# Layer-1 cross attention: the next weights prepared in eleven single operations over four steps

### Which function is being tuned?

```python
def _L1_xattn_ref(x, y, Wq, bq, Wk, bk, Wv, bv, ...):
    y_main = y[:, :-DCA, :]                       # 4080 rows
    q = _ln((x @ Wq + bq).reshape(b, s1, H, HD), qn_w, qn_b)
    kv = jnp.concatenate([y_main @ Wk + bk, y_main @ Wv + bv], axis=-1)
    kv = kv.reshape(b, s2, H, 2 * HD)
    k = _ln(kv[..., :HD], kn_w, kn_b)             # layer norm of each head's key
    v = kv[..., HD:]
    ctx = _attn(qT, k.transpose(0, 2, 1, 3), v.transpose(0, 2, 1, 3))   # softmax attention
    ...
    return ctx @ Wo + bo

x = x + _L1_xattn_ref(_layernorm(x, axis=-1), ctx_1024, ...)
```

### Which lines change?

The three or two operations that stood together in a part, each followed by a wait for its own end, become eleven parts of one operation each. They are called behind the maxima k = 5 and 7 of step 1 and k = 2, 5 and 7 of steps 2, 3 and 4. Each waits for the operation before it by the count of `chain_w`; the wait for the loaded weights stays in part 0. The two casts to fp32r become maxima over one element. The last part signals `w_ready`.

```diff
--- before.py
+++ after.py
@@ -1326,7 +1326,8 @@
     N, STEPS, LAG = order.chunks, order.steps, order.score_lag
     STACKS, VALUES, SUMS = SPAN + 2, SPAN + 3, 8
     PER = NCH // SPAN
-    PREPARED_AT = (2, 3, 4, 6)
+    PREPARED_AT = [(step, k) for step in (1, 2, 3, 4) for k in (2, 5, 7)][1:]
+    WEIGHT_PARTS = len(PREPARED_AT)
     HALVES = [2 if m % NCH < NCH - 1 else 1 for m in range(N)]
     ADDED = [2 * sum(HALVES[:m]) for m in range(N + 1)]
     with ExitStack() as ctx:
@@ -1716,37 +1717,39 @@
 
             def prepare_weights(g, part):
 
-                done = [11 * g + (0, 3, 6, 9)[part]]
                 par = g % 2
-
-                def then_wait(instruction):
-
-                    done[0] = done[0] + 1
-                    instruction.then_inc(chain_w, 1)
-                    dve.wait_ge(chain_w, done[0])
-
                 if part == 0:
                     dve.wait_ge(w_loaded, 32 * g + 32)
                     if g == 0:
                         dve.wait_ge(bias_rows_ready, 5)
                     at_least(dve, kv_done, NCH * (g - 1))
-                    then_wait(nc.vector.tensor_reduce(mean, keys, AX_X, ALU.add))
-                    then_wait(nc.vector.tensor_reduce(b_mean[:], bias, AX_X, ALU.add))
-                    then_wait(nc.vector.tensor_scalar(w_mean[:], w_mean[:], -1.0 / HD, None, ALU.mult))
+                at_least(dve, chain_w, WEIGHT_PARTS * g + part)
+                if part == 0:
+                    last = nc.vector.tensor_reduce(mean, keys, AX_X, ALU.add)
                 elif part == 1:
-                    then_wait(nc.vector.tensor_scalar(b_mean[:], b_mean[:], -1.0 / HD, None, ALU.mult))
-                    then_wait(nc.vector.tensor_tensor(keys, keys, mean.unsqueeze(3).to_broadcast([P, CC, HG, HD]),
-                                                      ALU.add))
-                    then_wait(nc.vector.tensor_tensor(bias, bias, b_mean[:].unsqueeze(2).to_broadcast([2, HG, HD]),
-                                                      ALU.add))
+                    last = nc.vector.tensor_reduce(b_mean[:], bias, AX_X, ALU.add)
                 elif part == 2:
-                    then_wait(nc.vector.tensor_copy(w_hi[:, par], w_raw[:]))
-                    then_wait(nc.vector.tensor_copy(bk_high[:].bitcast(F32R), bk_raw[:]))
-                    then_wait(nc.vector.tensor_scalar(bk_raw[:], bk_raw[:], of_raw, None, ALU.mult))
+                    last = nc.vector.tensor_scalar(w_mean[:], w_mean[:], -1.0 / HD, None, ALU.mult)
+                elif part == 3:
+                    last = nc.vector.tensor_scalar(b_mean[:], b_mean[:], -1.0 / HD, None, ALU.mult)
+                elif part == 4:
+                    last = nc.vector.tensor_tensor(keys, keys, mean.unsqueeze(3).to_broadcast([P, CC, HG, HD]), ALU.add)
+                elif part == 5:
+                    last = nc.vector.tensor_tensor(bias, bias, b_mean[:].unsqueeze(2).to_broadcast([2, HG, HD]), ALU.add)
+                elif part == 6:
+                    last = nc.vector.tensor_reduce(w_hi[:, par], w_raw[:].unsqueeze(3), AX_X, ALU.max)
+                elif part == 7:
+                    last = nc.vector.tensor_reduce(bk_high[:].bitcast(F32R), bk_raw[:].unsqueeze(2), AX_X, ALU.max)
+                elif part == 8:
+                    last = nc.vector.tensor_scalar(bk_raw[:], bk_raw[:], of_raw, None, ALU.mult)
+                elif part == 9:
+                    last = nc.vector.scalar_tensor_tensor(bk_rows[0:2, par, :], bk_high[:], of_high, bk_raw[:],
+                                                          ALU.mult, ALU.add)
                 else:
-                    then_wait(nc.vector.scalar_tensor_tensor(bk_rows[0:2, par, :], bk_high[:], of_high, bk_raw[:],
-                                                             ALU.mult, ALU.add))
-                    then_wait(nc.vector.tensor_tensor(w_lo[:, par], w_raw[:], w_hi[:, par].bitcast(F32), ALU.subtract))
+                    last = nc.vector.tensor_tensor(w_lo[:, par], w_raw[:], w_hi[:, par].bitcast(F32), ALU.subtract)
+                last.then_inc(chain_w, 1)
+                if part == WEIGHT_PARTS - 1:
+                    dve.wait_ge(chain_w, WEIGHT_PARTS * (g + 1))
                     nc.vector.sem_inc(w_ready, 1)
 
             def split_queries():
@@ -1832,7 +1835,7 @@
                 nc.vector.tensor_tensor(attnT[:, g, :], attnT[:, g, :], total[:, 0, :], ALU.add).then_inc(norm_chain, 1)
 
             split_queries()
-            for part in range(4):
+            for part in range(WEIGHT_PARTS):
                 prepare_weights(0, part)
             for n in range(STEPS + 3):
                 p = n - order.max_lag
@@ -1848,8 +1851,8 @@
                         invert_sums(u // PER, k - 4)
                     if k in (1, 2) and closed >= 0 and closed % NCH == 0:
                         (normalise, add_normed)[k - 1](closed // NCH)
-                    if k == 5 and n % NCH in PREPARED_AT and g < NG:
-                        prepare_weights(g, PREPARED_AT.index(n % NCH))
+                    if (n % NCH, k) in PREPARED_AT and g < NG:
+                        prepare_weights(g, PREPARED_AT.index((n % NCH, k)))
                 if n < N:
                     variances(n)
                 if order.closes(p):
```

### What did one profiled run look like?

The page is one execution under the profiler, slowest core; times in us unless marked ns, Lnnn a source line. Parts: engine busy times, 40 slices in busy tenths (PEclk is TensorE's granted clock), DMA queues, the critical chain, the costliest instruction groups (busy, mean ns, idle before and its releaser), DMA issues. The chain is left out here.

```text
span 1965.9 us, 32387 instructions
## 1 busy us (share of the span) xinstructions
PE 1721.1 (88%) x10530; PEld 1343.8 (68%) x10530; DVE 1120.7 (57%) x2642; ACT 1113.6 (57%) x2300; POOL 286.2 (15%) x203
## 2 busy tenths in 40 slices
PE   7689999999999999999989997659989999885554
PEld 6478888888888888888847654357777777542322
DVE  4455655556666555565423313457786866437966
ACT  5367777777777777777713200026666566517722
POOL 2000000000000000000000000025545454501900
PEclk9799999999999999999999988679999999985567
DMA  7000000000000000000142320032222222630000
GB/s 270 3 6 7 3 5 5 5 3 5 5 5 3 5 5 3 5 5 3 60 177 78 108 97 15 35 91 62 69 60 69 63 66 66 223 115 1 1 1 11
DMA packets 53762, 89.41 MB, mean 45 GB/s; under 512 B 9489, under 2 KB 19225, under 8 KB 52514
## 3 DMA queue, kind: packets, MB, share of 16 engines
q1 hardware_dynamic: 53666, 88.17, 14.4%
HBM read 60.88 MB, written 0.52 MB: 31 GB/s over the span
## 5 line engine op out<-in xcount | busy, mean ns | idle before, releaser
L488 PE MATMUL cross_pc_ps<-layer_ctx_hl,cross_pt_hi 128*128 128x512 f32 x1024 | 371.3, 402 | 1.9 <-DVE cross_pt_lo L640 1.8
L640 DVE TENSOR_TENSOR cross_pt_lo<-cross_t_ps,cross_pt_hi 128x512 fp32r<-128x512 f32 x256 | 165.6, 687 | 333.2 <-ACT cross_pt_hi L583 333.2
L490 PE MATMUL cross_pc_ps<-layer_ctx_hl,cross_pt_lo 128*128 128x256 f32 x1024 | 286.9, 280 | 0.0
L488 PEld LDWEIGHTS cross_pc_ps<-layer_ctx_hl,cross_pt_hi 128*128 128x128 f32 x1024 | 192.4, 188 | 47.8 <-ACT cross_pt_hi L583 2.5
L1773 DVE TENSOR_REDUCE cross_chunk_max<-cross_ps 128x1 f32<-128x512 f32 (+1 forms) x256 | 172.1, 685 | 89.0 <-PE cross_ps L1522 87.3
L490 PEld LDWEIGHTS cross_pc_ps<-layer_ctx_hl,cross_pt_lo 128*128 128x128 f32 x1024 | 193.3, 189 | 3.7
L1648 ACT ACTIVATE layer1cross_probs<-cross_ps 128x512 f32<-128x512 f32 x256 | 145.9, 596 | 70.7 <-PE cross_ps L1552 64.8
L571 ACT ACTIVATE cross_probs<-cross_probs,cross_negmax 128x512 f32<-128x512 f32 x256 | 183.7, 731 | 2.3 <-DVE cross_negmax L662 2.3
L651 DVE CUSTOM_DVE_ANT_0 cross_probs<-cross_s_ps,cross_rrms 128x512 f32<-128x512 f32 x256 | 166.0, 684 | 17.6 <-ACT cross_rrms L563 11.9
L550 ACT ACTIVATE cross_sq_hi<-cross_k_ps 128x512 fp32r<-128x512 f32 x128 | 76.6, 599 | 173.7 <-PE cross_k_ps L447 173.7
L1459 POOL TENSOR_TENSOR cross_halves<-layer1cross_probs 128x512 f32<-128x512 f32 x120 | 153.0, 1302 | 13.2 <-ACT layer1cross_probs L1648 13.2
(11 more groups left out here) (362 smaller groups left out, 3651.5 us busy)
## 6 DMA issues: line engine op xcount, KB each, us to landing
cross_stacks<-cross_k_hi SPq DMA_DIRECT2D x256, 64.0 KB, 2.0
cross_stacks<-cross_k_lo SPq DMA_DIRECT2D x128, 64.0 KB, 2.0
queries_wq<-in_wq SPq DMA_DIRECT2D x4, 1024.0 KB, 8.8
queries_raw<-in_ctxT SPq DMA_DIRECT2D x4, 1024.0 KB, 8.0
queries_raw<-in_ctx SPq DMA_DIRECT2D x4, 1024.0 KB, 5.7
layer_rows_w<-in_wo SPq DMA_DIRECT2D x4, 1024.0 KB, 8.2
layer_wide_w<-in_wq_s SPq DMA_DIRECT2D x4, 1024.0 KB, 13.6
layer_rows_w<-in_wo_s SPq DMA_DIRECT2D x1, 4096.0 KB
```

What stands on the lines that cost most here:

```text
L488: nc.tensor.matmul(pc_ps[:, q, :], pt_hi[:, q, cols], ctx_hl[:, tile, :], start=(tile == 0), stop=False)
L490: last = nc.tensor.matmul(pc_ps[:, q, 0:CD], pt_lo[:, q, cols], ctx_hl[:, tile, 0:CD], start=False, stop=(tile == NT - 1))
L640: nc.vector.tensor_tensor(pt_lo[:, q, :], t_ps[:, q, :], pt_hi[:, q, :].bitcast(F32), ALU.subtract).then_inc(ptlo_done, 1)
```

### How long did it take before?

| what | value |
|---|---|
| median of 3 runs | 1972.42 us (1964.01 to 1972.85) |
| the profiled execution's own time | 1967.57 us |
| its span | 1965.9 us |
| TensorE matmuls (PE) | 1721.1 us busy, 88% |
| VectorE (DVE) | 1120.7 us busy, 57% |
| ScalarE (ACT) | 1113.6 us busy, 57% |
| GpSimd (POOL) | 286.2 us busy, 15% |
| 1390 to 1500 us (inside the layer-1 cross attention) | PE 100.70, DVE 82.42, ACT 68.04, POOL 55.07 us of 110 us, granted clock 1.00 |

### What was expected?

TensorE was taken as the busiest engine, paced by in-order VectorE at the end of each closing step. Waits of 19 us plus 3 us for slow matmuls less 7.5 us given back made about +14.5 us: 1987 us, range 1977 to 1997.

### What happened to the run time?

Slower: a run takes 0.68% more time than it did.

The changed kernel took 1980.39 us (median; 1978.49 to 1982.93) against 1968.38 us for the kernel before beside it. The ratio over all runs of both kernels is 1.0068 (the two medians alone give 1.0061), with a 95% interval of 1.0052 to 1.0083: 0.7% slower.

What follows compares the result with a forecast made beforehand.

Steps and rivals of the forecast that it cites:

- That VectorE paces TensorE at the end of a closing step: Layer-1 cross attention: in-order VectorE paces TensorE there; the turn of the shifts waited 0.87 us for VectorE's last split.
- That the weights come 7.4 us too late: Step 1, behind the sixth maximum: load issued at 1504.48 us, landing about 1507.1 us, so VectorE would stand 7.4 us.
- The price of the three waits: Three groups prepared in the loop: 22 us, less about 1 us each of swallowed waits, so 19 us.
- slow clock: After long idle, TensorE's 256-column matmuls take 0.41 instead of 0.28 us: 1.5 us for two stalls, 3 us.
- What the broken bursts give back: VectorE's bursts of up to three operations, broken up, return 2.5 us per group, 7.5 us in all.
- The sum: Whole kernel: 19 + 3 - 7.5, about +14.5 us, giving 1987 us.
- The strongest way to the other side: TensorE works ahead through most of the stall and broken bursts return 4 us and more per group, leaving 1966 us.

### Why was the prediction right?

The main cause of the 12 us: the change moved VectorE's wait for the next weights one step forward, ahead of the moment at which they are loaded. VectorE stood 12.5, 7.7 and 7.8 us in the three groups prepared inside the loop, which cost 23.4 us. Breaking up the bursts, the two or three weight operations that had stood in a row, gave 12.5 us of it back. With the load issued ahead of the stack transfers and nothing else changed, the changed kernel fell from 1980.4 to 1956.5 us; with the wait alone moved forward, the kernel before rose from 1970.3 to 1993.8 us.

- **That VectorE paces TensorE at the end of a closing step** held. In the last of the three waits TensorE finished its values and sums, and then its wait for the shifts grew from 0.87 to 6.48 us. In the first group, while the pipeline fills, TensorE was held elsewhere: 7.9 us ahead of the turn of the keys.
- **That the weights come 7.4 us too late** held in two of the three groups: 7.7 and 7.8 us, as the load landed about 2.95 us after issue (1511.35 to 1514.30 us) and not 2.6 us. The first wait was 12.5 us, because no maxima stand ahead of it while the pipeline fills. But the kernel before had VectorE wait 6.17 us for ScalarE there, so that it cost 8.1 us and not 12.5.
- **The price of the three waits**, put at 19 us and 3 us more for a slow clock, 22 us, measured 23.4 us. The half clock came: behind 6.48 us of idle, TensorE was granted 0.50 of its clock in the stretch from 1518 to 1524 us, and 256-column matmuls took 0.41 instead of 0.28 us. In the last group TensorE's wait grew by 5.6 us, where the forecast had 6.3 us a group, while the loop lost 7.7 us; so about 2 us lie in the slow stretch, where the forecast had 1.5 us in two of the three. That split is worked out, not isolated.
- **What the broken bursts give back** was mis-sized: 7.5 us forecast, 12.5 us measured. The step that failed was that part of the bursts was hidden already and most operations stay as long as they were. With the two casts alone replaced by maxima in the kernel before, the burst shrank by 2.64 us, and the step by 2.65 to 2.67 us: nothing of it had been hidden. And other operations became shorter in their new places. Before (min/median/max ns, over the group ahead of the loop and the three inside it):

```profile
L1738 DVE TENSOR_TENSOR cross_w_raw<-cross_w_raw,cross_w_mean x4: 424/922/1417, 1285.0 to 1525.1; 128x256 f32<-128x256 f32 x4
L1743 DVE CAST cross_w_hi<-cross_w_raw x4: 428/1572/1590, 1285.8 to 1538.4; 128x512 fp32r<-128x512 f32 x4
L1749 DVE TENSOR_TENSOR cross_w_lo<-cross_w_raw,cross_w_hi x4: 693/1661/1670, 1287.2 to 1566.7; 128x512 fp32r<-128x512 f32 x4
```

and after:

```profile
L1736 DVE TENSOR_TENSOR cross_w_raw<-cross_w_raw,cross_w_mean x4: 416/441/457, 1283.6 to 1529.6; 128x256 f32<-128x256 f32 x4
L1740 DVE TENSOR_REDUCE cross_w_hi<-cross_w_raw x4: 676/676/686, 1284.4 to 1539.3; 128x512 fp32r<-128x512 f32 x4
L1749 DVE TENSOR_TENSOR cross_w_lo<-cross_w_raw,cross_w_hi x4: 668/670/692, 1286.1 to 1554.2; 128x512 fp32r<-128x512 f32 x4
```

The last line is the same subtraction on the same tiles: 1.66 us in a burst, 0.67 us behind a maximum. The prediction had no term for this. It had none for the clock behind the bursts either: in the kernel before, the granted clock was 0.57 from 1341 to 1345 us and again from 1546 to 1550 us, behind the bursts of the first and third group, where TensorE had been busy for 1.45 and 2.72 of the 4 us ahead, and these steps took 11.68 and 11.63 us; the same step of the second group stayed at full clock, behind 2.75 busy us of 4, and took 10.45 us. Why the clock fell in one of these two and not in the other is not shown. In the changed kernel with the early load these steps ran at full clock and took 10.36 to 10.51 us. So an estimated 2.4 of the 12.5 us, the 1.2 us by which each of the two steps was longer, are the clock's in these executions; this is not isolated.

- **The sum** was +14.5 us forecast. In the loop's steps it was +10.9 us (23.4 - 12.5); the spans differ by 12.2 us and the medians by 12.0 us, and the last 1.3 us, outside these steps, were not taken apart. The waits came out 1.4 us dearer and the gain 5 us larger than forecast. That the sum came as near as it did is in part luck, since the two errors pull against each other.
- **The strongest way to the other side** was that TensorE works ahead through most of the wait and the broken bursts return 4 us and more in every group. Its second half nearly came: 4.1, 3.6 and 4.8 us in the three groups. Its first half failed on the order of TensorE's work: what lies behind the sums needs the shifts.

### What carries over to other kernels?

An operation that is moved earlier takes its waits along: look up in the trace when the transfer it needs is issued, and what stands ahead of that in the issuing queue. Here 4.87 of 7.82 us of a wait passed before the load was issued, behind twelve small issues; putting it ahead of them turned a loss of 0.7% into a gain of 0.7%. On an engine that works in order, a wait in the middle of a step costs whatever stands behind it that another engine needs. Breaking a burst of VectorE operations that runs beside GpSimd into single ones gave 12.5 us here, but it did not shorten every operation: look up each one in its new place.

### What did the runs show of the hardware?

A VectorE cast of 2x128 elements, 0.21 us ahead of the loop, took 1.18 us in a burst beside GpSimd's additions, about the 1.25 to 1.3 us of one addition; a maximum over one element that does the same work took 0.27 us in the same place, in the same burst. The Trainium skill, on the page "SBUF — State Buffer", section "Who interferes with whom", says that VectorE and GpSimd share one pair of ports, held for a whole instruction, which casts in a two-port mode and instructions with two SBUF inputs need and reductions do not. The trace agrees: the maximum into the high part takes 0.68 us ahead of the loop and inside it, while the cast goes from 0.43 to 1.57 us and the subtraction with two inputs from 0.69 to 1.66 us.

Place can do as much as kind. With the operations spread and the casts kept, a single cast of 128x512 elements between two maxima took 0.42 us beside GpSimd's additions, and it was the two additions that grew, to 2.76 us from 2.54 us with the maximum in its place. But standing singly does not make an operation short. In the changed kernel:

```profile
1550.42 5.62 POOL L1460 TENSOR_TENSOR cross_halves<-layer1cross_probs 128x512 f32<-128x512 f32 x4
...
1551.68 1.43 DVE L1746 SCALAR_TENSOR_TENSOR cross_bk_rows<-cross_bk_high,cross_row_kinds,cross_bk_raw 2x128 fp32r<-2x128 f32 x1
...
1554.23 0.67 DVE L1749 TENSOR_TENSOR cross_w_lo<-cross_w_raw,cross_w_hi 128x512 fp32r<-128x512 f32 x1
```

The first of these VectorE operations, 0.34 us ahead of the loop, stayed as long as it was in the burst of the kernel before (1.44 us); the second became short beside the same four additions. Two others (`cross_bk_raw`, with the mean added and with the row scaled) fell from 1.25 and 1.20 us to 0.27 us in places where GpSimd was idle, so they say nothing about place.

That an operation which meets a running addition lasts until this has ended would explain the 1.2 us per operation of a burst. The ends fit it: the last operation of the burst with the casts, in the kernel before, ended at 1542.41 us and the last of GpSimd's four additions at 1542.33 us; a single 2x128 cast ended at 1517.59 us and the addition beside it at 1517.51 us. No run varied the length of GpSimd's additions, so it stays open.
